# Loads, stores, halo copies, sign doubling and the last borders given to other engines' queues

### Which function is being tuned?

```python
def dynamic(x, w1, b1, w2, b2):              # layers 0, 2, 3
    pooled = x.mean(axis=(2, 3))
    kernels = (relu(pooled @ w1 + b1) @ w2 + b2).reshape(b, 32, 3, 3)
    return depthwise_conv3x3(x, kernels)     # one 3x3 kernel per image and channel
def signed(x, W):                            # layer 1
    return conv3x3(sign(x), sign(W))
x = x + dynamic(_gn(x), *L0)                 # _gn: 16 groups of 2 channels
x = x + signed(_gn(x), L1_W)
x = x + dynamic(_gn(x), *L2)
x = x + dynamic(_gn(x), *L3)
```

### What was edited?

- Loads: SyncE loads patch 0 of every pair; ScalarE loads patch 1, five pairs at the start and each further one when a pair has landed. Stores: SyncE stores patch 0, ScalarE patch 1.
- Halo copies of stage 0: SyncE takes rows and columns, one copy of a whole batch for each kind, and GpSimd the corners. Stage 1 is as before. In stage 2 SyncE takes the four column copies, and GpSimd the rows and the four small corner copies.
- The doubling of a window's signs is issued by GpSimd. The one for window w + 2 stands ahead of GpSimd's last addition of window w.
- The borders of stage 2 are done by VectorE: two batches ahead of the first pair, the others after the eviction of every second pair.

```diff
 EARLY_SLOTS = 4
 LATE_SLOTS = 5
 IN_FLIGHT = 3
+LOADS_AHEAD = 5
 BANKS = 2 * THIRDS
 BEHIND = 2
 
...
              (HALF + RIGHT, 8, 8, HALF, 8, 0), (RIGHT, 8, 8, 0, 8, 1),
              (HALF + 6, 1, 1, 127, 1, -WS - 1), (14, 1, 1, 56, 1, -WS + 1),
              (HALF + 22, 1, 1, 71, 1, WS - 1), (30, 1, 1, 0, 1, WS + 1)]
-FIRST_ROWS = [(0, 16, 8, 56, 1, -WS), (1, 16, 8, HALF + 56, 1, -WS),
-              (2, 16, 8, 0, 1, WS), (3, 16, 8, HALF, 1, WS)]
-FIRST_COLS = [(LEFT, 8, 8, HALF + 7, 8, -1), (HALF + LEFT, 8, 8, HALF + 3, 8, 0),
-              (RIGHT, 8, 8, 4, 8, 0), (HALF + RIGHT, 8, 8, 0, 8, 1),
-              (14, 56, 2, 60, 63, -WS), (30, 56, 2, 4, 63, WS),
-              (6, 1, 1, 127, 1, -WS - 1), (HALF + 14, 1, 1, 56, 1, -WS + 1),
-              (22, 1, 1, 71, 1, WS - 1), (HALF + 30, 1, 1, 0, 1, WS + 1)]
+FIRST_SIDES = [(0, 16, 8, 56, 1, -WS), (1, 16, 8, HALF + 56, 1, -WS),
+               (2, 16, 8, 0, 1, WS), (3, 16, 8, HALF, 1, WS),
+               (LEFT, 8, 8, HALF + 7, 8, -1), (HALF + LEFT, 8, 8, HALF + 3, 8, 0),
+               (RIGHT, 8, 8, 4, 8, 0), (HALF + RIGHT, 8, 8, 0, 8, 1)]
+FIRST_CORNERS = [(14, 56, 2, 60, 63, -WS), (30, 56, 2, 4, 63, WS),
+                 (6, 1, 1, 127, 1, -WS - 1), (HALF + 14, 1, 1, 56, 1, -WS + 1),
+                 (22, 1, 1, 71, 1, WS - 1), (HALF + 30, 1, 1, 0, 1, WS + 1)]
+
+SP_COPIES = [FIRST_SIDES, LATE_COLS, LATE_COLS[:4]]
+POOL_COPIES = [FIRST_CORNERS, LATE_ROWS, LATE_ROWS + LATE_COLS[4:]]
 
 
 def shape_constants():
...
 def parts_of(d, b):
 
     first = b * BATCH_PAIRS
-    if d == 0 or slot_of(d, first) == LATE_SLOTS - 1:
+    if d > 0 and slot_of(d, first) == LATE_SLOTS - 1:
         return [(first, 1), (first + 1, 1)]
     return [(first, BATCH_PAIRS)]
 
 
-def copies_until(bt, rows):
+def copies_until(bt, kinds):
 
     total = 0
     for t in range(bt % IN_FLIGHT, bt + 1, IN_FLIGHT):
         d, b = t // BATCHES, t % BATCHES
-        if rows:
-            total += len(FIRST_ROWS) if d == 0 else len(LATE_ROWS) * len(parts_of(d, b))
-        else:
-            total += len(FIRST_COLS if d == 0 else LATE_COLS) * len(parts_of(d, b))
+        total += len(kinds[d]) * len(parts_of(d, b))
     return total
 
 
...
         first_half = sem("first_half")
         acc_full = [sem(f"acc_full{k}") for k in range(THIRDS)]
         acc_free = [sem(f"acc_free{k}") for k in range(THIRDS)]
-        halo_rows = [sem(f"halo_rows{k}") for k in range(IN_FLIGHT)]
-        halo_cols = [sem(f"halo_cols{k}") for k in range(IN_FLIGHT)]
+        sp_halos = [sem(f"sp_halos{k}") for k in range(IN_FLIGHT)]
+        pool_halos = [sem(f"pool_halos{k}") for k in range(IN_FLIGHT)]
         ones_in = sem("ones_in")
         border_done = sem("border_done")
         stage_clean = sem("stage_clean")
...
             elif d == 2:
                 wait_evicted(eng, PAIRS + pair + 1)
 
+        def double_signs(eng, w):
+
+            eng.wait_ge(sign_loaded[w % 2], 16 * 4 * (w // 2 + 1 + (FIRST_LOADS - 1) * (w % 2 == 0)))
+            of = sign_in[w % 2][:, 0:PLANES * PLANE].rearrange("p (h n) -> p h n", h=2)
+            row = 8 * PLANE
+            up, odd = of[0:SUBS], of[2 * SUBS:3 * SUBS]
+            down, even = of[3 * SUBS:P], of[SUBS:2 * SUBS]
+            for to, source in ((up[:, :, row:4 * row], odd[:, :, 0:3 * row]),
+                               (down[:, :, 0:3 * row], even[:, :, row:4 * row]),
+                               (up[:, :, PITCH:row], odd[:, :, 3 * row:4 * row - PITCH]),
+                               (down[:, :, 3 * row:4 * row - PITCH], even[:, :, PITCH:row])):
+                eng.dma_start(to, source).then_inc(sign_doubled[w % 2], 16)
+
+        def wait_halos(eng, bt):
+            eng.wait_ge(sp_halos[bt % IN_FLIGHT], 16 * copies_until(bt, SP_COPIES))
+            eng.wait_ge(pool_halos[bt % IN_FLIGHT], 16 * copies_until(bt, POOL_COPIES))
+
+        def fix_strips(eng, d, pair, kinds):
+
+            of = halo[:, 2 * slot_of(d, pair):2 * slot_of(d, pair) + 2]
+            by_patch = of.rearrange("p c (g w) -> p c g w", w=WS)
+            strips = (of[:, :, 0:WS], of[:, :, N - WS:N], by_patch[:, :, :, 0], by_patch[:, :, :, WS - 1])
+            for kind in kinds:
+                inside = C_INSIDE + 4 * min(d, 1) + kind
+                last = eng.tensor_scalar(strips[kind], strips[kind], cst[:, inside:inside + 1],
+                                         fill[:, d % 2, kind, pair:pair + 1], ALU.mult, ALU.add)
+            return last
+
...
+        def load_pair(eng, patch, g):
+
+            at = slice(HALF * (1 - patch), HALF * (2 - patch))
+            if g < PAIRS - 1:
+                eng.dma_start(y[at, 2 * g:2 * g + 2, :].rearrange("p c n -> p (c n)"),
+                              patch_rows(x, patch, slice(2 * g, 2 * g + 2)).rearrange("m j c n -> m j (c n)"))\
+                    .then_inc(loaded[g], 16)
+                return
+            for k in range(THIRDS):
+                for c in range(C - 2, C):
+                    eng.dma_start(y[at, c, k * KN:(k + 1) * KN],
+                                  patch_rows(x, patch, slice(c, c + 1))[:, :, 0, k * KN:(k + 1) * KN])\
+                        .then_inc(last_loaded[k], 16)
+
+        def store_pair(eng, patch, g):
+            eng.dma_start(patch_rows(out, patch, slice(2 * g, 2 * g + 2)).rearrange("m j c n -> m j (c n)"),
+                          y[HALF * patch:HALF * (patch + 1), 2 * g:2 * g + 2, :]
+                          .rearrange("p c n -> p (c n)")).then_inc(stored[g], 16)
+
         def patch_rows(dram, patch, chans):
 
             rows = dram.rearrange("(m h j) c g w -> h m j c (g w)", h=2, j=4)[patch]
...
 
         @block.sync
         def _(sp):
-            def cols(bt):
+            def copies(bt):
                 d, b = bt // BATCHES, bt % BATCHES
                 for first, count in parts_of(d, b):
                     wait_ring(sp, d, first + count - 1)
                     wait_source(sp, d, first + count - 1)
-                    copy_halo(sp, FIRST_COLS if d == 0 else LATE_COLS, d, first, count, halo_cols[bt % IN_FLIGHT])
+                    copy_halo(sp, SP_COPIES[d], d, first, count, sp_halos[bt % IN_FLIGHT])
 
             def load_signs(w, chans):
 
...
                         signs[q:q + SUBS, chans, w * WROWS * PITCH // 2:(w * WROWS * PITCH + PLANE) // 2]
                         .rearrange("x c n -> c x n")).then_inc(sign_loaded[w % 2], 16)
 
...
             sp.dma_start(cst[:], consts[:, 0:C_KEPT]).then_inc(params_in, 16)
             sp.dma_start(raw, w_dense).then_inc(params_in, 16)
...
+            for g in range(PAIRS):
+                load_pair(sp, 0, g)
 
             sp.wait_ge(cleared, 1)
             for bt in range(BATCHES):
-                cols(bt)
+                copies(bt)
 
 
             wait_multiplied(sp, PAIRS - 2)
...
             write_signs(sp, BATCHES - 1, slice(0, PLANE // 2), sign_out_top)
             sp.wait_ge(sign_out_top, 16)
             load_signs(0, slice(EARLY_CH + BATCH_CH, C))
-            double_signs(0)
 
             sp.wait_ge(sign_ready, PAIRS)
             write_signs(sp, BATCHES - 1, slice(PLANE // 2, STAGED // 2), sign_out_rest)
...
                 if w >= 2:
                     sp.wait_ge(dense_full, 2 * 8 * D_HALVES * (w - 1))
                 load_signs(w, slice(0, C))
-                double_signs(w)
 
             wait_source(sp, 1, 0)
             for late in range(2):
...
                 sp.dma_start(halo[at:at + 1].rearrange("p c n -> p (c n)"),
                              consts[late:late + 1, C_UNIT:C_UNIT + N].unsqueeze(1)
                              .to_broadcast([1, 2 * LATE_SLOTS, N])).then_inc(ones_in, 16)
-            for bt in range(BATCHES, ND * BATCHES):
-                cols(bt)
+            for bt in range(BATCHES, 2 * BATCHES):
+                copies(bt)
+            for b in range(BATCHES + 2):
+                if b < BATCHES:
+                    copies(2 * BATCHES + b)
+                for g in range((b - 2) * BATCH_PAIRS, (b - 1) * BATCH_PAIRS):
+                    if g >= 0:
+                        wait_evicted(sp, 2 * PAIRS + g + 1)
+                        store_pair(sp, 0, g)
 
             for g in range(PAIRS):
                 sp.wait_ge(stored[g], 32)
...
             nc.gpsimd.memset(part(0, A_W[0], F32), 1.0).then_inc(cleared, 1)
             pool.wait_ge(cleared, 1)
 
-            def rows(bt):
+            def copies(bt):
                 d, b = bt // BATCHES, bt % BATCHES
-                for first, count in parts_of(d, b) if d else [(b * BATCH_PAIRS, BATCH_PAIRS)]:
+                for first, count in parts_of(d, b):
                     wait_ring(pool, d, first + count - 1)
                     wait_source(pool, d, first + count - 1)
-                    copy_halo(pool, FIRST_ROWS if d == 0 else LATE_ROWS, d, first, count, halo_rows[bt % IN_FLIGHT])
+                    copy_halo(pool, POOL_COPIES[d], d, first, count, pool_halos[bt % IN_FLIGHT])
 
```

(53 more changed lines are left out.)

### What did one profiled run look like?

How to read it: one execution, slowest core, us unless ns; L and a number is a source line. 1 busy time by engine, 2 the same in 40 slices (tenths; PEclk the granted TensorE clock), 3 DMA queues, 4 the chain that set the end, 5 groups by cost and what they waited for, 6 DMA issues and landing times.

```text
span 641.9 us, 9220 instructions; the slowest of 8 cores (633.9 to 642.0 us)
## 1 busy us (share of the span) xinstructions
PE 364.2 (57%) x3368; PEld 197.6 (31%) x3368; DVE 325.9 (51%) x919; ACT 231.3 (36%) x443; POOL 247.7 (39%) x370
## 2 busy tenths in 40 slices
PE   0000068666576770566666888786578564656354
PEld 0000044233233340444444654342235232223122
DVE  0643358625252310478899979786847533323121
ACT  0536551444444440346676405342330122212112
POOL 7000014134343200456676727644664232553420
PEclk9999996988897885888788769997976888878678
DMA  8999981445555364999990444565552578868667
GB/s 191 198 206 265 272 210 41 98 117 119 120 117 122 76 84 104 115 134 132 131 131 2 76 109 106 105 110 108 103 83 46 112 225 203 213 163 200 156 178 221
DMA packets 50969, 88.27 MB, mean 138 GB/s; under 512 B 36519, under 2 KB 39338, under 8 KB 46398
## 3 DMA queue, kind: packets, MB, share of 16 engines
q1 hardware_dynamic: 35816, 48.57, 37.3%
q0 software_dynamic: 11536, 19.53, 18.2%
q10 hardware_dynamic: 3574, 19.61, 9.9%
HBM read 36.55 MB, written 23.99 MB: 94 GB/s over the span
## 4 chain that ended last, share of the span: by engine, by line
SPq 25%; DMA 24%; PE 19%; DVE 9%; ACT 8%; POOL 7%; issue 4%; ACTq 2%; POOLq 0%; DVEq 0%
PE acc L1011 15%; DMA arena<-y 10%; DMA arena<-signs 8%; SPq L381 8%; SPq L474 7%; ACT arena L649 4%; POOL arena L555 4%; SPq L481 4%; SPq L467 3%; POOL arena L381 3%; DMA signs<-arena 3%; DMA y<-x 3%; ACT y L625 2%; SPq L451 2%; ACTq L713 2%
## 5 line engine op out<-in xcount | busy, mean ns | idle before, releaser
L1011 PE MATMUL acc<-y,arena 64*64 64x384 f32 x1152 | 242.0, 566 | 85.0 <-POOL arena L555 61.8
L1011 PE MATMUL acc<-arena 64*64 64x384 f32 x1152 | 241.8, 566 | 39.6 <-ACT y L625 29.7
L555 POOL TENSOR_SCALAR arena<-arena,cst,fill 128x48 f32<-128x48 f32 (+1 forms) x192 | 90.1, 489 | 194.0 <-DMA arena<-y 119.8
L1011 PEld LDWEIGHTS acc<-y,arena 64*64 64x64 f32 x1152 | 104.6, 154 | 171.3 <-issue 128.8
L625 ACT ACTIVATE y<-acc 128x768 f32<-128x768 f32 x100 | 80.6, 806 | 206.9 <-PE acc L1011 168.5
L1011 PEld LDWEIGHTS acc<-arena 64*64 64x64 f32 x1152 | 96.1, 154 | 68.3 <-issue 36.0
L972 PE MATMUL acc<-b_sb,cst 128*128 128x288 f32 x126 | 48.3, 548 | 91.1 <-DMA y<-x 84.0
L578 POOL TENSOR_TENSOR y<-arena,y 128x1536 f32<-128x1536 f16 x18 | 64.8, 3630 | 69.2 <-DVE arena L914 69.2
L1087 PE MATMUL acc<-arena,wd 128*64 128x384 fp8e4 (+2 forms) x768 | 62.3, 332 | 45.6 <-DMA arena<-arena 45.6
L381 POOL DMA_DIRECT2D arena<-y x114 | 62.3, 552 | 14.4 <-PE acc L1011 13.7
L972 PEld LDWEIGHTS acc<-b_sb,cst 128*128 128x128 f32 x126 | 31.9, 262 | 104.7 <-issue 88.4
(11 more groups left out here) (78 smaller groups left out, 288.1 us busy)
## 6 DMA issues: line engine op xcount, KB each, us to landing
out<-y ACTq DMA_DIRECT2D x32, 576.0 KB, 7.6
y<-x SPq DMA_DIRECT2D x30, 576.0 KB, 39.7
arena<-y POOLq DMA_DIRECT2D x52, 141.0 KB, 5.2
arena<-signs SPq DMA_DIRECT2D x20, 250.0 KB, 7.4
arena<-x POOLq DMA_DIRECT2D x32, 141.0 KB, 6.7
arena<-arena SPq DMA_DIRECT2D x12, 375.0 KB, 4.5
signs<-arena POOLq DMA_DIRECT2D x7, 625.0 KB, 4.0
arena<-y SPq DMA_DIRECT2D x26, 144.0 KB
```

Source lines behind the costliest of these rows:

```text
L555: fix = nc.gpsimd.tensor_scalar(strips[kind], strips[kind], cst[:, inside:inside + 1], fill[:, d % 2, kind, pair:pair + 1], ALU.mult, ALU.add)
L1011: nc.tensor.matmul(acc[patch * HALF:(patch + 1) * HALF, 2 * k + odd, 0:KN], own[:, int(is_halo)], moving, start=not upper, stop=bool(upper))\
```

### What were the times without the change?

| | |
|---|---|
| time, median of 3 runs | 650.34 us (649.7 to 650.88) |
| profiled execution, its own time | 644.43 us |
| its span on the slowest core | 642.0 us |
| spans of the 8 cores | 633.9 to 642.0 us |
| granted TensorE clock of the cores | 0.844 to 0.858 |
| busy: TensorE matmul / VectorE / GpSimd / ScalarE | 364.2 / 325.9 / 247.7 / 231.3 us |
| DMA packets, bytes | 50969, 88.27 MB |
| queue of SyncE (q1) | 35816 packets, 48.57 MB |
| queue of GpSimd (q0) | 11536 packets, 19.53 MB |
| queue of ScalarE (q10) | 3574 packets, 19.61 MB |

### Faster or slower?

The kernel now needs 3.2% more time.

The changed kernel takes 670.79 us (median of 4, 666.89 to 680.37) against 650.02 us before: a ratio of 1.0319, 95% interval 1.0294 to 1.0344. It is slower by about 20.8 us. Times are medians over all executions of a kernel; the ratios compare the faster executions alone, since some executions of any kernel run in a slower state, so a ratio can differ a little from the quotient of two medians.

A forecast was written before the change was run, and what follows sets the result against it. The prediction took waits between GpSimd's copies and borders to bound the last depthwise stage, with the DMA engines as next limit. Its sum was 650.3 - 10 - 5 + 1 = 636 us, with 623 to 649 holding it 8 times in 10.

The forecast's parts named there:

- -10 us in stage 2: Last depthwise stage: copies of several batches overlap, 15 us a batch instead of 16.1 and 17.4, 6 batches give about 10 us.
- -5 us in the dense stage: Dense stage: next sign loads start sooner, 1 us for each of four windows, 1 to 2 more at the last signs' write.
- +1 us at the initial loads: Initial loads: engines already full, so two queues give nothing; halo copies compete with the last loads, plus 1 us.
- Stage 0, "unchanged" in the forecast: First depthwise stage: left unchanged, with no term in the sum.
- VectorE had room for the borders: Last depthwise stage: borders go to VectorE, busy 9.77 of 40 us there, so copies of several batches overlap.
- the limit that the forecast named: Last depthwise stage: DMA engines limit next, about 13.5 us of transfers a batch, taken as 15 us with imperfect filling.
- in-order blocking: VectorE waits for halos, GpSimd for signs; 2 us on each of 6 batches and 6 windows: 658 us; slower 0.15.

### Why was the prediction wrong?

The forecast was 636 us and faster; measured were 670.8 us, 3.2% slower than before. It summed three terms, -10 us in stage 2 (the last depthwise stage), -5 us in the dense stage and +1 us at the initial loads, and left stage 0, the first depthwise stage, as it was. Below, "measured" is the mean of the 8 cores for a stretch between products. Three costs were missed, +17.9 us at the loads, +8.5 us in stage 0 and +7.5 us between stages 1 and 2. Of the two gains, the one in the dense stage came smaller, and the one in stage 2 came in its size but mostly not in the way that was forecast.

**The initial loads, forecast +1 us, measured +17.9 us: the step that failed, and the main cause.** The prediction said: the loads already fill the DMA engines, so two queues give nothing, and the halo copies that compete with the last loads cost 1 us. It did not look at what stood behind the moved loads in ScalarE's queue: the six parameter loads, on which the first instruction of VectorE waits, and through it the statistics of ScalarE, and through them ScalarE's later loads of x. VectorE's first instruction, which waits for the parameters, started at 57.5 us instead of 21.7 (mean of the cores). With the parameter loads put ahead of the loads of x and nothing else altered, it started at 19.4 us, the first product at 101.3 us instead of 124.5, and the kernel took 647.96 us, a ratio to the kernel before of 0.9937 (0.9878 to 0.9996). So this one order of issue made the kernel clearly slower; without it the kernel is level with the one before or barely faster. That two queues bring no time was right: with all loads of x on SyncE again the kernel took 650.49 us. The forecast cost of 1 us did not show either: in these two runs the first product started at 101.3 and 102.8 us, 5.3 and 3.8 us earlier than in the kernel before. What brought these few us was not tried.

**Stage 0, "unchanged" in the forecast, measured +8.5 us.** The forecast put this term at nothing and gave no reason. The column copies, which went pair by pair, now go once for a batch of two pairs, together with the row copies from the same queue, and wait until both halo slots of the batch are free. With the old grouping and the old queues put back alone the stage took 125.8 us instead of 133.6. With the row and column copies kept on SyncE but issued pair by pair it took 118.9 us (in a run that also gave the doubling, a step of the dense stage, back to SyncE), and GpSimd then waited 5.06 us instead of 9.62 for the copies of a batch before its borders. So the regrouping moved the moment at which the copies may start.

**The gap between stages 1 and 2, not in the sum, measured +7.5 us.** The prediction judged that VectorE had room for the borders by its busy time within stage 2 (9.77 of 40 us) and not by its place on the chain ahead of that stage. There the weights come from VectorE alone, and the borders stand behind them. VectorE's timeline in the kernel after:

```profile
526.06 0.50 DVE L793 TENSOR_TENSOR arena<-shared,near 128x32 f32<-128x32 f32 x4
526.47 0.42 DVE L854 TENSOR_TENSOR acc<-acc,rstd 128x252 f32<-128x252 f32 x1
...
527.71 3.34 DVE L763 COPY_PREDICATED shared<-masks,acc 128x336 f32<-128x336 uint8 x6
531.09 0.53 DVE L767 COPY_PREDICATED shared<-masks,shift 128x336 f32<-128x336 uint8 x1
531.66 4.79 DVE L448 TENSOR_SCALAR arena<-arena,cst,fill 128x48 f32<-128x48 f32 x16
```

The first weights are ready at 526.6 us; 5 us of scaling for the later channels and the first border strips come before the first product at 533.0 us. With the borders of the first two batches back on GpSimd alone, the gap was 14.7 us again, stage 2 took 131.1 us instead of 126.4, and the kernel took 666.3 us.

**Stage 2, forecast -10 us, measured -11.1 us: the size is right in good part by luck.** The forecast was that a batch would take 15 us instead of the 16.1 and 17.4 us read before, six times over, as copies of several batches overlap until the DMA engines are full. The first products of the batches, mean of the 8 cores, say otherwise. From the second batch to the last, six steps went from 111.4 to 106.3 us, so from 18.6 to 17.7 us a batch, and gave 5.1 us. The first batch went from 16.2 to 11.3 us. In the kernel before, VectorE scaled the weights for the later channels beside the first products (502.10 to 507.28 us on the slowest core, the first product at 499.8); now the borders stand behind that work and the first product behind both, so it is done in the gap. By these timelines the 4.9 us went with the longer gap; they are no gain of the overlap that was forecast. The last batch gave 1.1 us. From the last product of stage 1 to that of stage 2 the change brought 3.6 us (152.2 to 148.6), and with the borders of the first two batches back on GpSimd 6.4 us (145.8).

The borders of the third to the last batch, on the slowest core, before (GpSimd) and after (VectorE):

```profile
531.91 3.78 POOL L555 TENSOR_SCALAR arena<-arena,cst,fill 128x48 f32<-128x48 f32 x8 [19.91 <-DMA arena<-y]
...
619.56 3.78 POOL L555 TENSOR_SCALAR arena<-arena,cst,fill 128x48 f32<-128x48 f32 x8 [12.64 <-DMA arena<-y]
```

```profile
560.99 2.44 DVE L448 TENSOR_SCALAR arena<-arena,cst,fill 128x48 f32<-128x48 f32 x8 [11.90 <-DMA arena<-y]
...
574.63 2.45 DVE L448 TENSOR_SCALAR arena<-arena,cst,fill 128x48 f32<-128x48 f32 x8 [2.21 <-DMA arena<-y]
...
599.88 2.44 DVE L448 TENSOR_SCALAR arena<-arena,cst,fill 128x48 f32<-128x48 f32 x8 [14.30 <-DMA arena<-y]
...
646.19 2.44 DVE L448 TENSOR_SCALAR arena<-arena,cst,fill 128x48 f32<-128x48 f32 x8 [1.49 <-DMA arena<-y]
```

Five steps took 87.7 us before, 17.5 us each, and take 85.2 us after, 17.0 us each. The loop of copy, border and next copy on GpSimd is gone, and the batches now come in twos, the borders of two close together and then a long wait. The chain of waits after, start, length, what, has SyncE's issues and longer copies in place of that loop:

```profile
575.56 5.66 SPq L382
...
590.17 9.69 DMA arena<-y
...
625.45 20.65 DMA arena<-y
```

The longest copy on the chain takes 20.65 us, against 12.98 before. The DMA share rose from 0.81 to 0.84 only, so a full set of engines, the limit that the forecast named, was not reached. What holds the copies back was not tried: the split of the stores, which shares SyncE's queue with the column copies, was never undone alone.

**The dense stage, forecast -5 us, measured -3.2 us** from the last product of stage 0 to the first of stage 1 (151.4 to 148.2): the right sign and mechanism, a smaller size. Without the doublings in SyncE's queue its loads of signs start sooner. The forecast counted 4 us for this, and 1 to 2 us more ahead of the products. The stretch of the products gained 9.8 us, 4.7 us were lost behind it, and the stretch ahead of it grew by 1.9 us instead of shrinking. With the doubling back on SyncE (and stage 0's side copies pair by pair) the products took 94.7 us and the stretch behind them 32.3 us, as before the change. The chain after:

```profile
319.24 7.68 DMA arena<-signs
...
327.20 1.59 POOL arena L435 x3
328.79 5.70 DMA arena<-arena
...
334.53 9.72 PE acc L1124 x128
...
348.36 8.83 DMA arena<-signs
...
357.48 2.13 POOL arena L435 x4
359.62 3.14 POOL y L602
...
368.42 5.20 DVE y L965
...
386.53 2.01 DVE y L965
```

The loads on the chain are every second one now, 29.1 us apart, or 14.6 us for a window against 15.5 before. By this chain the limit has become the two sign buffers (load, double, multiply, load again). GpSimd's addition (L602) stands behind the doubling, which waits for the load. So in-order blocking, which the prediction named as the strongest way to a slower kernel, did happen there, within the 4.7 us behind the products. It happened in stage 2 too, where VectorE waited up to 14.30 us for copies, at 599.88 us, ahead of its evictions; what that cost was not tried. It is not what made the kernel slower: the main cause was the order of the loads. The prediction's figure for that case, some 658 us, is not what its terms give either: 2 us lost 12 times is 24 us, which makes 660 us on top of 636, or 675 us if the two gains are left out.

### What carries over to other kernels?

Before moving a DMA to another engine's queue, list what that queue carries behind it and who waits for it; small loads that gate the start belong ahead of the large ones, as here, where their order in one queue was worth 22.8 of 670.8 us. Price a move to a less busy engine on the chain at the place where the work will stand, not by the engine's busy share, and measure a stage together with the gap ahead of it, as work can move from one to the other. Merging DMAs also merges their waits: the merged one starts when the last of its sources or slots is free.

With the parameter loads first, the old copies of stage 0 and the borders of the first two batches of stage 2 on GpSimd, the same change ran at 638.67 us, a ratio of 0.9822 (0.9775 to 0.9869).

### What did the runs show that was not expected?

- Two queues with work share the DMA engines by packets, not by bytes: 258 packets with 1.90 MB beside 259 packets with 0.05 MB in the same 10 us. A queue of small rows beside one of 9216-byte rows moved one byte for each 38 of the other's.
- With all eight side copies of stage 0 issued pair by pair by SyncE, though that means twice as many DMAs, the stage took 118.9 us, 6.2 us less than in the kernel before; 126 to 128 us were expected.
- One addition of VectorE took 5.20 us at 368.42 us and 2.01 us at 386.53 us, the same operation on the same shape; the other four in this stage took 1.98 to 2.16 us. What slowed it was not tried.
